# A two-layer decoder on one core: the first loads split over two queues, the first norms ahead of the weight folding, and the experts found by a search of the eight largest scores

### What does this kernel compute?

```python
# step 1: 16 heads of 8, all weights act on one head's 8 features
c_q = einsum('bhtd,ld->bhtl', xh, W_DQ);   q_c = einsum('bhtl,dl->bhtd', c_q, W_UQ)
q_c_norm = rms_norm(q_c, q_norm_w);        q = concat([q_c_norm, q_c_norm @ W_QR.T])
c_kv = einsum('bhtd,ld->bhtl', xh, W_DKV); kv = einsum('bhtl,dl->bhtd', c_kv, W_UKV)
k_c, v_c = kv[..., :8], kv[..., 8:]
k = concat([rms_norm(k_c, k_norm_w), xh @ W_KR.T])
x = x + (softmax(q k^T * 8**-0.5 + causal) v_c) W_O^T      # xh = heads of layernorm(x)
# steps 2-5: local cross attention, gated recurrence, relative attention, a matrix per position
# step 6: experts
scores = sigmoid(x @ w_gate.T)                             # 16 experts in 4 groups of 4
group_scores = top_k(scores by group, 2)[0].sum(-1)
masked = where(group is one of the 2 best groups, scores, -inf)
idx = top_k(masked, 4)[1]                                  # of equal scores the lower index
w = scores[idx] / (scores[idx].sum(-1) + 1e-6)
x = x + sum over e of w_e * (silu(x @ w1_e.T) * (x @ w3_e.T)) @ w2_e.T + shared expert
```

### What was edited?

At the start, the rows of batches 0 to 3, the first half of the constants and four small weights are issued from ScalarE's queue, and five small weights, the remaining rows and the other constants from SyncE's; before, GpSimd issued all rows as one transfer, and SyncE the rest, the constants first. DVE takes the statistics of batches 0 and 1 and applies the norm of batch 0 before it waits for the weights, and TensorE turns batch 0 before it folds. The copies that place the mask blocks move behind the folding and the first projection. The two smallest memsets of GpSimd go first.

In the experts' routing, the two comparisons of 16 by 16, the tie steps on GpSimd (on DVE for the first group) and the count are gone. In their place, DVE's max gives the eight largest masked scores of a token; the last four of those are overwritten with -2, which only the four pad columns hold; match_replace then writes -4 over the first occurrence of each of the eight values, so that the four chosen experts, and the pads, read -4. Each runs once per batch, four times per group. The number of routing steps stays 27, and the pieces are laid between other tiles.

```diff
@@ -248,12 +248,12 @@
         group_gt = sb("group_gt", [S, 4, 4, 4])
         group_eq = sb("group_eq", [S, 4, 4, 4])
         group_rank = sb("group_rank", [S, 4, 4])
-        masked = sb("masked", [S, 4, 4, 4])
-
-        scores_space = pos_score[:, :, :, :].rearrange("s a h k -> s (a h k)")
-        expert_gt = scores_space[:, 0:1024].rearrange("s (k e f) -> s k e f", k=4, e=EX)
-        expert_eq = scores_space[:, 1024:2048].rearrange("s (k e f) -> s k e f", k=4, e=EX)
-        expert_rank = sb("expert_rank", [S, 4, EX])
+        PADS = 4
+        FOUND = -4.0
+        masked = sb("masked", [S, 4, EX + PADS])
+        masked_scores = masked[:, :, 0:EX].rearrange("s k (g e) -> s k g e", g=4)
+        largest8 = sb("largest8", [S, 4, 8])
+        struck = sb("struck", [S, 4, EX + PADS])
         chosen = sb("chosen", [S, 4, EX])
         total = sb("total", [S, 4])
         combine = sb("combine", [S, 4, EX])
...
@@ -471,17 +471,16 @@
                 last = pe.transpose(q.ln_bank[:, k * S:(k + 1) * S], xn4[:, k, :], ident)
             last.then_inc(q.xnT_ps, 1)
         F = Phase()
-        [F.cast, F.gate, F.scores, F.route, F.ties, F.split, F.cT_ps, F.cT, F.h1, F.h3, F.silu, F.gated, F.a,
+        [F.cast, F.gate, F.scores, F.route, F.pads, F.split, F.cT_ps, F.cT, F.h1, F.h3, F.silu, F.gated, F.a,
          F.y, F.x, F.spread, F.zeroed] = sems(
-            "f", "cast gate scores route ties split cT_ps cT h1 h3 silu gated a y x spread zeroed")
+            "f", "cast gate scores route pads split cT_ps cT h1 h3 silu gated a y x spread zeroed")
         share_norm(F, 3 * NB + NB // 2)
         F.h1_bank, F.h3_bank = bank[0:2], bank[2:4]
         F.combine_bank, F.y_bank, F.ln_bank, F.gate_bank = bank[4], bank[5], bank[6], bank[7]
         NG = NB // 4
         ROUTE_STEPS = 27
-        EQUAL, GREATER, RANK = 16, 17, 17
-
-        ROUTE_AT = {2: (0, 8), 3: (8, 15), 4: (15, 16), 5: (16, 17), 7: (17, 18), 8: (18, ROUTE_STEPS + 1)}
+
+        ROUTE_AT = {2: (0, 8), 3: (8, 15), 5: (15, 18), 7: (18, 23), 8: (23, ROUTE_STEPS + 1)}
         done = Phase()
         [done.out] = sems("done", "out")
         block = ctx.enter_context(nc.Block())
...
@@ -687,14 +687,12 @@
         @block.sync
         def _(sp):
-            sp.dma_start(consts[:, :], t["consts"]).then_inc(ld.c, 16)
-            for dst, src in [(w_dq, t["L0_attn_W_DQ"]), (w_uqT, t["L0_attn_W_UQ"]),
-                             (w_dkv, t["L0_attn_W_DKV"]), (w_ukvT, t["L0_attn_W_UKV"]),
-                             (w_qr, t["L0_attn_W_QR"]), (w_kr, t["L0_attn_W_KR"]),
-                             (w_oT, t["L0_attn_W_O"]),
-                             (qnw, t["L0_attn_q_norm_w"].partition_broadcast(128)),
-                             (knw, t["L0_attn_k_norm_w"].partition_broadcast(128))]:
+            for dst, src in [(w_dkv, t["L0_attn_W_DKV"]), (w_ukvT, t["L0_attn_W_UKV"]),
+                             (w_dq, t["L0_attn_W_DQ"]), (w_uqT, t["L0_attn_W_UQ"]),
+                             (w_qr, t["L0_attn_W_QR"])]:
                 sp.dma_start(dst[:, :], src).then_inc(ld.w, 16)
+            sp.dma_start(X[:, FIRST:NB, :], t["x"].rearrange("b s d -> s b d")[:, FIRST:NB, :]).then_inc(ld.rows, 16)
+            sp.dma_start(consts[:, C_SIN:C_END], t["consts"][:, C_SIN:C_END]).then_inc(ld.c2, 16)
             for dst, src in [(w_qx[:, :], t["L0_xattn_Wq"]), (w_cx[:, :], t["L0_xattn_Wc"])]:
                 sp.dma_start(dst, src).then_inc(ld.b, 16)
             sp.dma_start(w_kv[:, :], t["L0_xattn_Wkv"]).then_inc(ld.b, 16)
@@ -799,18 +797,20 @@
         @block.gpsimd
         def _(pool):
-            pool.dma_start(X[:, :, :], t["x"].rearrange("b s d -> s b d")).then_inc(ld.x, 16)
+            pool.memset(minus_half[:, :], -0.5).then_inc(k0.half, 1)
+            pool.memset(squares[:, :, HD:HD + 1], RMS_EPS).then_inc(k0.half, 1)
             pool.memset(stacks[:, :, :, :], 0.0).then_inc(k0.zero, 1)
+            pool.wait_ge(k0.half, 2)
+            ln_rstd(pool, A, 0)
             pool.wait_ge(k0.zero, 1)
             pool.memset(stacks[:, KEY, :, MAX_SLOT:MAX_SLOT + 2], 1.0).then_inc(k0.zero, 1)
+            ln_rstd(pool, A, 1)
             pool.memset(values[:, :, :, :], 0.0).then_inc(k0.ones, 1)
             pool.wait_ge(k0.ones, 1)
             for half in range(2):
                 ones_at = half * GW // 2 + HD
                 last = pool.memset(values[:, :, half:H:2, ones_at:ones_at + 1], 1.0)
             last.then_inc(k0.ones, 1)
-            pool.memset(minus_half[:, :], -0.5).then_inc(k0.half, 1)
-            pool.memset(squares[:, :, HD:HD + 1], RMS_EPS).then_inc(k0.half, 1)
             pool.memset(w_kvx[:, :, :, :], 0.0).then_inc(k0.kvzero, 1)
             pool.memset(v8[:, :, :, :], 0.0).then_inc(k0.kvzero, 1)
             pool.wait_ge(k0.kvzero, 2)
...
@@ -982,48 +979,28 @@
             position_weights()
             def experts():
-                by_expert = [S, 4, EX, EX]
-                lower_e = consts[:, C_TIE_E:C_TIE_E + EX * EX].rearrange("s (a e f) -> s a e f", a=1, e=EX)\
-                    .broadcast_to(by_expert)
-
-                def ties(g):
-
-                    wait(pool, F.route, g * ROUTE_STEPS + EQUAL)
-                    pool.tensor_tensor(out=expert_eq[:, :, :, :], in0=expert_eq[:, :, :, :], in1=lower_e, op=ALU.mult)\
-                        .then_inc(F.ties, 1)
-                    wait(pool, F.ties, 2 * g + 1)
-                    wait(pool, F.route, g * ROUTE_STEPS + GREATER)
-                    pool.tensor_tensor(out=expert_gt[:, :, :, :], in0=expert_gt[:, :, :, :], in1=expert_eq[:, :, :, :],
-                                       op=ALU.add).then_inc(F.ties, 1)
-
                 pool.wait_ge(E.x, 1)
                 ln_group_rstd(pool, F, 0)
                 ln_group_rstd(pool, F, 1)
                 with pool.Fori(1, NG - 1) as g:
                     ln_group_rstd(pool, F, g + 1)
-                    ties(g)
-                ties(NG - 1)
             experts()
         @block.vector
         def _(dve):
+            dve.wait_ge(ld.x, 16)
+            ln_stats(dve, A, 0, 0)
             dve.wait_ge(ld.c, 16)
-            dve.wait_ge(ld.w, LOADS)
             dve.tensor_copy(identb[:, :], ident).then_inc(k0.cast, 1)
             dve.tensor_copy(causalb, consts[:, C_CAUSAL:C_CAUSAL + S]).then_inc(k0.cast, 1)
+            ln_apply(dve, A, 0, 0)
+            ln_stats(dve, A, 1, 1)
             for turned in range(2):
                 dve.memset(mask_blocks[:, turned, 1 + turned, :], 0.0)
                 dve.memset(mask_blocks[:, turned, 2 - turned, :], MASKED)
-            dve.wait_ge(k0.mask, 1)
-            for half in range(2):
-                rows = slice(half * STACK, (half + 1) * STACK)
-                keys_first = A.key_bank.bitcast(BF16)[rows, half * STACK:(half + 1) * STACK]
-                queries_first = consts[rows, C_CAUSAL + half * STACK:C_CAUSAL + (half + 1) * STACK]
-                for turned, triangle in enumerate([keys_first, queries_first]):
-                    last = dve.tensor_copy(mask_blocks[rows, turned, 0:4:3, :], triangle.unsqueeze(1).broadcast_to([STACK, 2, STACK]))
-            last.then_inc(k0.mask, 1)
+            dve.wait_ge(ld.w, LOADS)
             dve.tensor_scalar(qnws[:, :], qnw[:, :], SCALE, None, ALU.mult).then_inc(k0.qnws, 1)
             dve.wait_ge(k0.qnws, 1)
             dve.tensor_tensor(qkw[:, 0, :], qnws[:, :], knw[:, :], ALU.mult).then_inc(k0.qkw, 1)
@@ -1040,6 +1017,16 @@
                 dve.tensor_tensor(wblk[:, w, :, :],
                                   bank[2][:, w * HD:(w + 1) * HD].unsqueeze(1).broadcast_to([128, H, HD]),
                                   hmask, ALU.mult).then_inc(k0.fold, 1)
+
+            def place_masks():
+                dve.wait_ge(k0.mask, 1)
+                for half in range(2):
+                    rows = slice(half * STACK, (half + 1) * STACK)
+                    keys_first = A.key_bank.bitcast(BF16)[rows, half * STACK:(half + 1) * STACK]
+                    queries_first = consts[rows, C_CAUSAL + half * STACK:C_CAUSAL + (half + 1) * STACK]
+                    for turned, triangle in enumerate([keys_first, queries_first]):
+                        last = dve.tensor_copy(mask_blocks[rows, turned, 0:4:3, :], triangle.unsqueeze(1).broadcast_to([STACK, 2, STACK]))
+                last.then_inc(k0.mask, 1)
             def rms_sum(n):
                 wait(dve, A.sq, n + 1)
...
@@ -1134,10 +1120,8 @@
                 key_3(n, n)
                 key_parts(n)
-            ln_stats(dve, A, 0, 0)
-            ln_apply(dve, A, 0, 0)
-            ln_stats(dve, A, 1, 1)
             ln_apply(dve, A, 1, 1)
+            place_masks()
             dve.wait_ge(k0.half, 2)
             rms_sum(0)
             ln_stats(dve, A, 2, 2)
...
@@ -1496,13 +1483,23 @@
                 best2 = best[:, 1, :, :].rearrange("s k g -> s (k g)")
                 gscore = group_score[:, :, :]
                 by_group = [S, 4, 4, 4]
```

(74 more changed lines are left out.)

### What does the profiler show before the change?

One profiled execution on the slowest core, in us unless ns is written; L12 is line 12 of the kernel. 1 busy time (PEld: TensorE's weight loads), 2 busy tenths in 40 slices (PEclk: granted clock), 3 DMA queues, 4 the chain that ended last, 5 costly groups with the idle time before them and its releaser, 6 DMA issues. The chain is left out here.

```text
span 1320.9 us, 39634 instructions
## 1 busy us (share of the span) xinstructions
PE 1066.4 (81%) x11991; PEld 699.1 (53%) x11991; DVE 984.8 (75%) x3582; ACT 801.8 (61%) x1649; POOL 569.9 (43%) x753
## 2 busy tenths in 40 slices
PE   2688888874888878886897788888887749999998
PEld 0455555542444444443784566566565526666665
DVE  2599999964777777775564589999998568888884
ACT  1499999972777777774232688888886322432331
POOL 4799999922222222220100466566566601121220
PEclk9999999995999999998898899999998778999999
DMA  7100000001000000000220698888887330000000
GB/s 218 21 3 2 0 0 0 1 2 55 11 2 0 0 0 0 0 1 14 60 60 17 173 236 234 236 233 233 232 236 188 105 120 0 17 9 8 8 9 16
DMA packets 170477, 91.25 MB, mean 69 GB/s; under 512 B 8922, under 2 KB 168804, under 8 KB 170132
## 3 DMA queue, kind: packets, MB, share of 16 engines
q1 hardware_dynamic: 169860, 88.05, 24.4%
q0 software_dynamic: 528, 2.10, 0.6%
HBM read 52.11 MB, written 38.01 MB: 68 GB/s over the span
## 5 line engine op out<-in xcount | busy, mean ns | idle before, releaser
L833 POOL TENSOR_TENSOR rr<-ms_eps,minus_half 128x16 f32<-128x16 f32 x64 | 186.1, 2926 | 19.7 <-DVE ms_eps L1047 19.5
L560 PE MATMUL psum<-identb,stacks 128*128 128x128 bf16 x1800 | 138.9, 225 | 46.1 <-DVE stacks L1200 12.9
L1190 DVE TENSOR_REDUCE rowmax<-psum 128x4 f32<-128x768 f32 x128 | 123.0, 961 | 57.3 <-PE psum L2170 57.2
L560 PEld LDWEIGHTS psum<-identb,stacks 128*128 128x128 bf16 x1800 | 111.8, 100 | 79.1 <-issue 35.2
L1394 DVE CUSTOM_DVE_ANT_0 summed<-psum,pos_score 128x128 f32<-128x128 f32 x512 | 117.7, 284 | 24.1 <-PE psum L2371 19.2
L1972 ACT ACTIVATE pos_rows<-psum 128x512 f32<-128x512 f32 x72 | 43.0, 597 | 143.0 <-PE psum L2555 140.6
L2413 PE MATMUL psum<-consts,summed 128*128 128x128 f32 x512 | 84.7, 290 | 43.3 <-DVE summed L1400 41.4
L1858 ACT ACTIVATE probsT<-psum 128x512 f32<-128x512 f32 x128 | 76.5, 598 | 58.5 <-PE psum L655 39.3
L894 POOL TENSOR_TENSOR rest<-staged,stacks 128x128 f32<-128x128 f32 x32 | 13.7, 427 | 207.7 <-ACT stacks L543 207.7
L384 POOL TENSOR_TENSOR rstd<-vareps,minus_half 128x4 f32 (+1 forms) x16 | 16.9, 1054 | 193.4 <-DVE vareps L375 169.7
L1400 DVE TENSOR_TENSOR summed<-summed,topmost 128x512 f32<-128x512 f32 x128 | 96.6, 755 | 3.4
(11 more groups left out here) (322 smaller groups left out, 2881.4 us busy)
## 6 DMA issues: line engine op xcount, KB each, us to landing
skew<-pos_rows SPq DMA_DIRECT2D x128, 258.0 KB, 3.7
pos_score<-skew SPq DMA_DIRECT2D x128, 256.0 KB, 4.0
X<-in_x_dram POOLq DMA_DIRECT2D x1, 2048.0 KB, 11.6
ctxT<-in_ctx_dram SPq DMA_DIRECT2D x1, 2048.0 KB, 10.6
yT<-in_ctx_dram SPq DMA_DIRECT2D x32, 64.0 KB, 1.8
ctxT<-in_ctx_dram SPq DMA_DIRECT2D x32, 64.0 KB, 1.8
out_dram<-X SPq DMA_DIRECT2D x8, 256.0 KB, 2.3
pos_rows<-in_ctx_dram SPq DMA_DIRECT2D x25, 64.0 KB, 1.9
```

The costliest lines, as they stand in the source:

```text
L560: last = pe.transpose(turned[:, t, :], stacks[:, which, 2 * t:2 * t + 2, :].rearrange("s h k -> s (h k)"), identb[:, :])
L833: pool.tensor_tensor(out=rr[:, par, i * H:(i + 1) * H], in0=ms_eps[:, i * H:(i + 1) * H], in1=minus_half[:, 0:H], op=ALU.pow).then_inc(A.r ...
L1190: dve.tensor_reduce(rowmax[:, par, PT * r:PT * r + PT].rearrange("s (h b) -> s b h", b=2), B.max_space, AX.X, ALU.max, negate=True).then_i ...
```

### What were the times without the change?

| what | before |
|---|---|
| median of 3 runs | 1322.66 us (1322.48 to 1323.55) |
| the profiled execution, and its span | 1322.74 us, 1320.9 us |
| TensorE (PE) busy | 1066.4 us, 81% |
| VectorE (DVE) busy | 984.8 us, 75% |
| ScalarE (ACT) busy | 801.8 us, 61% |
| GpSimd (POOL) busy | 569.9 us, 43% |
| mean granted TensorE clock | 0.953 of full speed |

### Faster or slower?

| | before | after |
|---|---|---|
| median | 1323.06 us (1322.48 to 1323.55, 4 runs) | 1305.39 us (1301.14 to 1310.62, 4 runs) |
| the profiled execution, and its span | 1322.74 us, 1320.9 us | 1301.14 us, 1299.4 us |

The account below looks back on a forecast made before the run. The prediction took a load-and-fold chain to bound the start and TensorE, busy 29.47 of 30 us, the experts' stage. It summed 10 + 4.6 + 1 = 15.6 us off 1322.66, forecasting 1307 us, range 1299 to 1313.

Parts of the forecast that it names:

- The start: Kernel start up to the first projection: earlier weights 5.8 us, shorter folding 4.0, mask copies nearly 1; 10 us saved.
- the mask copies: Leaving the folding at the start, they save nearly 1 us, given back ahead of the first sum of squares.
- The 8 us for the weights: Start: estimated time for the last small weight, using half the old 7.6 us from issue to use; 5.8 us earlier.
- The first group's routing: Experts' stage, first group: exposed comparisons, ties and count of 6.2 us become searches of 1.6 us; 4.6 us saved.
- Groups 1 to 7: Experts' stage: TensorE is busy 29.47 of 30 us, so removed DVE and GpSimd work saves 1 us in all.
- The strongest way to slower: Searches cost 1.5 us each, starving TensorE some 3 us per group; late weights leave 5 us at the start: about 1335 us.

### Why was the prediction right?

The forecast was 1307 us, 15.6 us less than before; 1305.39 us was measured, 17.7 less. The sum had three terms, and one more belongs in it. The terms are measured in the first pair of traces, whose gain is 21.5 us; the medians show less (see the range), so that 15.6 lies closer to 17.7 than to what its terms should add up to, which is luck.

**The main cause of the measured outcome** is the start: with the start of the change alone the kernel took 1314.91 us, 11.8 less than before, with the new search alone 1319.24, 7.5 less, and the whole change gained 19.3 us in the same job. In the first pair of traces the two are nearer to each other: the start brings 9.9 us to the experts' step, and the routing 11.6, as 5.0 us of exposed search, 2.3 us that go with the clock and 4.3 us in the groups behind.

**The start, forecast 10 us, measured 11.0.** The forecast took 5.8 us for weights that arrive sooner, and 4.0 for a norm done before the small weights are folded, plus nearly 1 us for the mask copies, which comes back as a loss later. The first projection moved from 22.37 to 11.38 us: the weights were usable at 8.32 us instead of 13.84, 5.5 us sooner, and from there 3.1 us passed instead of 8.5, 5.5 less. The 8 us for the weights were half of the old 7.6 us from issue to use, a guess, and the first trace met it by chance: in seven other traces with the same start they were there at 6.83 to 7.14 us. In four of those the gain was lost again, since DVE's first multiplication of the folding was held up by a GpSimd memset. With the old loads put back under the new order the projection started at 18.27 us: the order is worth 4.1 us, the loads the other 6.9. The mask copies moved rather than vanished, as forecast: between the first projection and the first sum of squares 3.08 us pass instead of 2.60, and with the copies put behind that sum 2.60 again. By the last projection of the first attention 9.4 of the 11.0 us are left. Of the loss 0.5 is the masks; the rest, 1.1 us, is no effect of the change, since the same stretch took 1.3 us longer also in a kernel whose first stage was not changed (241.7 us against 240.4).

**The first group's routing, forecast 4.6 us, measured 5.0.** This was the exposed part: TensorE stood still for 7.56 us for the routing weights of group 0, and for 3.04 us after. The searches were taken at 0.2 us each, going by a neighbouring small operation, 1.6 us in all for the stretch; it took 1.4 us, and 6.2 before.

**Its echo in the clock, not in the sum, 2.3 us.** In the trace of before the granted clock was at its lower level (1.2 GHz, 0.50 in the row) in the 6 us behind the long wait, in which TensorE had stood idle:

```profile
...
1092.00:1098.00 6.00, 6.00 (x24) 4.63 (x23) 4.20 (x7) 3.39 (x4) 0.00 (x0) 0.50 0.00 0
...
```

In the profiled execution of the changed kernel it was 1.00 already from 1080 us on, behind the shorter wait, and from group 0's first product down (the last product of a tile) to group 1's 27.3 us passed instead of 29.7. It is not certain to come: in a second trace of the changed kernel it was 29.8 us, with a low clock again, in a third 27.3. With the old routing and the new start it was 29.4. Of the nine traces with the new search in all groups and nothing put back on GpSimd eight have 27.3 us.

**Groups 1 to 7, forecast 1 us, measured 4.3: the step that failed.** The forecast argued that TensorE is busy 29.47 of 30 us there, so that work taken from DVE and GpSimd is nearly worthless. The busy share hides small waits: it was 29.45 after, too. The profile models the ends of matmuls, and the spans of those that stand in line leave no gap. The intervals between the products down tell it: in group 4, two tiles took 3.21 and 3.28 us before and 2.82 after. In those two tiles the cause is not the amount of DVE work. With the old comparisons kept in groups 1 to 7 and only GpSimd's tie products left out, both intervals were 2.82 us; with the new search and the two GpSimd products put back on dead data, for whose results DVE never waits, the stretch from group 1's first product down to group 7's took 171.7 us instead of 165.4 and the kernel 6.7 us more. GpSimd's products hold up DVE: of four applications of the norm, 0.34 us each alone, one took 2.38 us, so that the mean became 0.85, and a comparison went from 1.22 to 2.13. The Trainium skill says this in "SBUF — State Buffer", section "SBUF: two separate sides": the shared ports are an exclusive lock for a whole instruction between GpSimd and a DVE operation that is in a two-port mode, or that has two SBUF inputs while the GpSimd operation reads SBUF. The traces agree: a multiplication with one PSUM input keeps its 0.69 us beside GpSimd's product, the comparison, which has two SBUF inputs, ends 1.1 us behind GpSimd's end, and the held application 0.09 us behind it. In which mode the application runs no trace shows.

**The range.** 1299 to 1313 us held all runs of the changed kernel in three jobs (1299.09 to 1311.16), the lowest by 0.1 us. The medians show 18 to 19 us and the first pair of traces 21.5. Much of what moves lies in a stage that the change does not touch, the relative attention, which sends its scores through DRAM: it took 296.4 and 296.5 us in the traces of that pair, and 298.0 to 304.5 in the twelve others, with landings of a median of 3.9 us in the first trace of the changed kernel and 5.1 in the second for the scores' transfer to DRAM. There is one trace of the kernel before, so that how much of this is in its medians stays open. The kernel with the new search alone gained only 7.5 us while its experts' step was 11.6 us shorter; its relative attention took 304.5 us. Why that stage varies is not explained.

**The strongest way to slower**, searches of 1.5 us each and late weights, did not come near: a max took 0.16 us, a match_replace 0.17 with 0.08 for loading its values.

### What carries over to other kernels?

In a stage where one engine is "98% busy", measure the interval from tile to tile before calling another engine's work free, and look for operations whose mean duration is well above their minimum: those are waits within an instruction, which no idle column shows. GpSimd work beside DVE is not free work: taking two 2.4 us products per group off GpSimd was worth 3.9 us over six groups of the experts' loop (169.8 to 165.9), and then replacing the comparisons and the count on DVE, 3.6 us per group, by the searches, some 1.4 us, only 0.5 us more (165.4). Where DVE's work lies matters as well: the same steps laid more evenly between the tiles gave another 1.6 us. At the start of a kernel, put in front of everything the few bytes that the first chain needs, run the part of the chain that needs the first arrival first, and keep large GpSimd memsets away from the moment when DVE starts its small, urgent operations.

### What did the runs show of the hardware that was not expected?

A GpSimd memset, which reads nothing, held up a DVE multiplication by a constant on SBUF, of eight elements per partition: 0.11 to 0.17 us alone, 1.71 to 1.90 us against a memset of 1.80 us, in four of the traces, always until the memset's end. In one of the four it had even begun just ahead of the memset (6.86 against 6.93 us); begun 0.11 us ahead or more, it was not held. Not every operation is: the next multiplication, of two SBUF tiles of the same size, ran beside the memset in three traces and took its 0.17 us. Since in seven of eight traces the weights arrived within 0.2 us of that memset's start, one kernel had two starts, 9.6 and 11.3 us, by chance of a landing. Not tried: moving the memset behind the folding; by these rows it should make 9.6 us, or less, the rule, when the weights are there by 7 us.

DVE's match_replace beside GpSimd's product was not held up (163 ns against 165), unlike the norm's application (0.85 us in the mean against 0.34). DVE's max never ran beside it.
